# Far tiles of rows scattered one at a time instead of two in flight

## What was changed

Two sends were in flight: tile n waited for tile n-2. They signal two semaphores in turn, `scattered_far` for sends 0, 2, 4 and `scattered_odd` for sends 1, 3, 5. Now tile n waits for tile n-1. Number and size of the sends, their order and their semaphores stay.

```diff
                 for j in range(NA, NT):
-                    if sent > 1:
-                        pool.wait_ge(sem(("scattered_far", "scattered_odd")[sent % 2]), 16 * (sent // 2))
+                    if sent:
+                        pool.wait_ge(sem(("scattered_odd", "scattered_far")[sent % 2]), 16 * ((sent + 1) // 2))
                     send_row("far", 0, k, j, odd=bool(sent % 2))
                     sent += 1
```

## The program it belongs to

```python
x = x + ga * attention(layernorm(x) * (1 + ca) + sa)      # three iterations, rows 0..308 only
h = layernorm(x) * (1 + cb) + sb
topk_probs, topk_idx = top_k(softmax(h @ router_w.T), 2)  # both gates divided by their sum
y = sum_k gate_k * (gelu(h @ w_fc[e_k] + b_fc[e_k]) @ w_proj[e_k] + b_proj[e_k])
x = x + gb * y
# block 1: a decaying recurrence along the rows, then experts again, the best one of eight
```

## Baseline

| | before |
|---|---|
| median time | 457.96 us |
| the profiled execution's own time | 452.0 us |
| its span | 450.3 us |
| granted TensorE clock, mean | 0.737 |
| busy: PE / DVE / ACT / POOL | 299.0 / 302.8 / 171.9 / 171.5 us |
| chain that ended last | PE 41%, DVE 30%, issue 10%, ACT 6%, POOL 5%, DMA 2% |
| scatter of rows (line 589), 48 sends | 49.1 us busy, 1024 ns each |

### One profiled run, no edit

How to read it: one execution, slowest core, us unless ns; L and a number is a source line. 1 busy time by engine, 2 the same in 40 slices (tenths; PEclk the granted TensorE clock), 3 DMA queues, 4 the chain that set the end, 5 groups by cost and what they waited for, 6 DMA issues and landing times.

```text
span 450.3 us, 7419 instructions
## 1 busy us (share of the span) xinstructions
PE 299.0 (66%) x2070; PEld 218.3 (48%) x2071; DVE 302.8 (67%) x859; ACT 171.9 (38%) x331; POOL 171.5 (38%) x281
## 2 busy tenths in 40 slices
PE   2776888679916789786787999307616300599960
PEld 1662226333313232586687999303615300589960
DVE  7587975895779795288726666565988770277850
ACT  1144453216702157252515555747006600345520
POOL 9582870840166700002664455400000077044450
PEclk9885556555965557979989999856875555699995
DMA  2599700000011120011213221594000012323310
GB/s 78 97 366 362 229 3 0 1 1 1 8 47 41 53 32 0 1 34 51 60 48 72 64 66 38 157 307 146 1 1 1 0 59 106 97 69 81 97 48 0
DMA packets 37805, 32.93 MB, mean 73 GB/s; under 512 B 10765, under 2 KB 28770, under 8 KB 37776
## 3 DMA queue, kind: packets, MB, share of 16 engines
q1 hardware_dynamic: 33792, 25.10, 20.0%
q0 software_dynamic: 3936, 7.49, 5.3%
q10 hardware_dynamic: 48, 0.00, 0.0%
HBM read 19.50 MB, written 13.98 MB: 74 GB/s over the span
## 4 chain that ended last, share of the span: by engine, by line
PE 41%; DVE 30%; issue 10%; ACT 6%; POOL 5%; DMA 2%; DVEq 2%; SPq 1%; another core or an unknown queue 1%; POOLq 0%; ACTq 0%
PE ps L1237 9%; PE ps L1248 7%; PE ps L1058 6%; PE ps L1033 5%; PE ps L1053 5%; DVE mx L1765 4%; POOL rows L589 4%; DVE hb L1910 2%; DVE stats L1373 2%; PE ps L1009 2%; PE ps L1080 2%; ACT wide L782 2%; SPq L293 1%; POOL out L601 1%
## 5 line engine op out<-in xcount | busy, mean ns | idle before, releaser
L589 POOL DMA_INDIRECT rows<-token_rows,posu x48 | 49.1, 1024 | 115.1 <-DVE token_rows L1688 73.0
L601 POOL DMA_INDIRECT back<-ys,places x39 | 38.6, 990 | 81.9 <-DVE ys L1921 72.4
L1910 DVE TENSOR_TENSOR hb<-ps,b_in 128x512 f32<-128x512 f32 x62 | 42.5, 686 | 36.6 <-PE ps L1237 31.9
L1248 PE MATMUL ps<-w_out,hg 128*128 x496 | 66.3, 278 | 0.7 <-issue 0.7
L1248 PEld LDWEIGHTS ps<-w_out,hg 128*128 128x128 f32 x496 | 61.0, 194 | 1.1 <-issue 0.9
L871 ACT ACTIVATE hg<-hb 128x512 f32<-128x512 f32 x62 | 39.1, 630 | 36.4 <-DVE hb L1910 23.4
L1765 DVE TENSOR_REDUCE mx<-ps 128x2 f32<-128x512 f32 (+2 forms) x48 | 44.4, 948 | 7.2 <-PE ps L1033 6.6
L1237 PE MATMUL ps<-xsT,w_now 128*128 128x128 f32 x256 | 38.6, 299 | 10.8 <-DVE hb L1910 5.2
L1033 PE MATMUL ps<-feat,qs 64*128 64x281 bf16 (+2 forms) x128 | 33.3, 431 | 14.1 <-DVE mx L1765 10.0
L1237 PEld LDWEIGHTS ps<-xsT,w_now 128*128 128x128 f32 x256 | 34.6, 210 | 12.9 <-issue 8.4
L770 ACT COPY qs<-ps 128x768 bf16<-128x768 bf16 (+1 forms) x21 | 15.3, 728 | 64.4 <-PE ps L1009 38.8
(11 more groups left out here) (388 smaller groups left out, 549.6 us busy)
## 6 DMA issues: line engine op xcount, KB each, us to landing
rows<-blank SPq DMA_DIRECT2D x20, 260.0 KB, 7.3
xs<-rows SPq DMA_DIRECT2D x62, 64.0 KB
w_in<-in_L_ffn_w_fc SPq DMA_DIRECT2D x1, 2048.0 KB, 15.5
w_in<-in_L_ffn_W SPq DMA_DIRECT2D x1, 2048.0 KB, 10.2
rest<-rows SPq DMA_DIRECT2D x23, 65.0 KB
token_rows<-in_L_attn_x SPq DMA_DIRECT2D x1, 832.0 KB, 8.3
wmod<-in_L_wmod SPq DMA_DIRECT2D x2, 384.0 KB, 4.6
rows<-token_rows,posu POOLq DMA_INDIRECT x48
```

Of the source, the lines that this page charges most:

```text
L589: pool.indirect_dma_start(ROWS[l], bass.IndirectOffsetOnAxis(ap=posu[:, k, j:j + 1], axis=0), token_rows[:, j, 0:WIDTH[l]], None).then_inc ...
L601: pool.indirect_dma_start(where, bass.IndirectOffsetOnAxis(ap=target[r] if l else places[:, t, :].bitcast(U32)[:, 0:1], axis=0), ys[:, r, ...
L1248: mm = pe.matmul(ps[:, 6 + c % 2, 0:D], hg[:, c % RING, n * P:(n + 1) * P], w_out[:, bass.ds(e * NB + n, 1), :], start=(n == 0), stop=(n = ...
L1910: v.tensor_tensor(hb[:, c % 2, :].rearrange("p (b t) -> p b t", b=NB), ps[:, c % RING if h_bank(l, t) is None else h_bank(l, t), :].rearra ...
```

## Measured

New time over old: 1.0131, so slower.

| | before | after |
|---|---|---|
| median of 20 runs each | 455.03 us | 458.36 us |
| ratio to before, 95% interval | | 1.0131 [1.0107, 1.0156] |
| span of the profiled execution | 450.3 us | 456.3 us |
| far scatter, first send to first load of a sorted tile | 38.4 us | 72.6 us |
| TensorE's first transpose of a sorted tile | 191.07 us | 196.32 us |

By the ratio the change makes the kernel 1.3% slower, about 6.0 us of 455. The ratio leaves out runs over 1.5% above the fastest of the same kernel, which are nine of the 20 before and none of the 20 after, so that here and in the experiments it need not be the quotient of the two medians, which is 1.0073 or 3.3 us here. Single runs spread from 449.09 to 460.41 us before and from 454.96 to 459.83 us after.

What follows compares the result with a forecast made beforehand. The third attention iteration bounds the kernel, the scatter beside it: 120.84 + 26 x 2.6 + 0.7 = 189.1 us, first load 191.4, 0.5 us late but hidden. Cost between no change and 1 us: 458.5 us, range 455.5 to 464.5.

Steps and rivals of the forecast that it cites:

- The bound: Third attention iteration on TensorE, VectorE and ScalarE sets the end; the far scatter runs beside it with 31.6 us of slack.
- 2.6 us a send, 26 times: GpSimd's far scatter from 120.84 us: each send waits for the previous landing, 2.6 us instead of 1.3, ending at 189.1 us.
- 31.6 us of slack: From SyncE's start of the sorted-tile loads at 159.25 us to TensorE's transpose of xs at 190.86 us.
- lateness in the forecast itself: First sorted-tile load lands at 191.4 us, 0.5 us after TensorE's transpose of xs started.
- The hidden part: VectorE takes the first hidden tile at 196.51 us, TensorE had it ready at 194.1, so 2.4 us of lateness are free.
- The rival that was written down: Far sends land later, 26 x 2.9 us: load 8.3 us late, 2.4 hidden, 464 us; slower by over 1%: 0.25.

Runs made afterwards that it cites:

- the early table load: The change in full, with a one-column gelu on ScalarE before its wait for the first sorted tile: 458.57 us against 454.67 us before, ratio 1.0131.
- two in flight, loads held to the projection: Kernel before, with SyncE's first loads of sorted tiles also waiting for attention's output projection: 456.37 us against 454.89 us, ratio 0.9937.
- two in flight, loads held to the norm: Kernel before, with SyncE's first loads of sorted tiles also waiting for the near rows' layer norm: 460.35 us against 454.89 us, ratio 1.0124.

## Looking back

### Why the time came out 1.3% longer

The forecast was 458.5 us, 0.1% above the 457.96 us of before that it started from, with "between no change and 1 us" as the cost; within 1% of no change was given 0.69, slower by over 1% 0.25. The kernel took 458.36 us, but in the same comparison the kernel before took 455.03 us. So the number was met by luck: the start, a median of three runs, lay 2.9 us too high, and the cost was put too low by 2.8 us (by the medians) to 5.4 us (by the ratio).

- **Main cause: TensorE waits for the first sorted tile.** With one send in flight the 26 sends took 72.6 us instead of 38.4, and TensorE, done with attention, waited 6.27 us for `xs`; its first transpose of a sorted tile followed attention's last transposes by 9.18 us instead of 2.71. With two in flight and only the loads held back to 7.4 us behind those transposes, the kernel was slower by 1.24% [0.61, 1.86], the whole change by 1.31% [1.07, 1.56]. With one in flight in just the first or the second round of 13, the scatter ended in time and the ratios were 0.994 and 0.9996. From attention's last transposes to the end of the traced span it took 269.2 us with the change and 267.9 us with the loads held back, but 261.9 to 264.1 us in the three kernels whose scatter ended in time. The cost sets in behind a threshold and is no price for each send.
- **The bound, right.** The prediction held that the scatter runs beside the path, costs nothing as long as it ends before attention, and would use up about 31 us of slack. The runs with half of the sends in a row bear this out.
- **The step that failed: 2.6 us a send, 26 times.** An undisturbed send did cost 2.57 us: 2.3 us to its landing and 0.27 us of issue. But the prediction took that size for all 26 from one send at the end of the first round and did not ask what would lie beside the later ones, once they were moved by 30 us. From the first send to the loads it took 72.6 us for 68.3, 4.3 us more. One landing took 4.39 us, beside VectorE's scaling of `w_out` and `b_out` (5.7 us), so that from this send to the next it took 4.66 us; with that scaling left out it took 2.62 us, and the loads came 2.2 us sooner. A second landing of 2.92 us lay beside VectorE's long rotations. A third of 3.23 us has no cause that I could show; at the same place, between 178 and 185 us, one or two sends in the kernels without the scaling and with the early table load took 3.2 to 3.3 us up to the next, and a transfer of 0.02 MB on the profile's instruction queue lies in that stretch each time. The Trainium skill, "SBUF — State Buffer", section "SBUF: two separate sides", says that a VectorE instruction in a two-port mode keeps GpSimd from writing the descriptors of its DMAs, and that one with two SBUF inputs gets the shared port pair for its whole length, but only against a GpSimd operation that reads SBUF. The stretched send agrees that GpSimd waits (2.91 us beside two-input multiplies, 0.97 us without them); which of the two it is, and the port itself, no run here singles out.
- **Slack read from one execution.** From the first far send to attention's last transposes it took 67.5 us in the trace before, but 65.4 us after and between 65.0 and 70.2 us in the experiments, whether sends were strung out or not. So the 31.6 us of slack could be 2 us less, and with the change they were. The terms, against the first matmul of a sorted tile at 191.07 us, are 0.4 us of lateness in the forecast itself, 4.3 us of longer sends, 0.9 us of a later first send, 1.2 us of attention ending earlier, less 0.3 us of a faster load: together 6.5 us, as measured. Where attention takes 70.2 us, the same sends would make TensorE only 1.6 us late (an estimate: 72.6 us and the 1.95 us of the load, against 70.2 and 2.71). That may be why the medians lie closer than the ratio says, and why single runs spread over 4.9 us with the change and 11.3 us before; no run here tests it.
- **The hidden part, right at the place where it was read and too large behind it.** The prediction held that 2.4 us of lateness would be hidden, since VectorE's layer norm of the near rows keeps the first bias waiting anyway. It did hide about 2.2 us up to the first bias: with the first transpose 2.8 or 6.5 us late, the bias was 0.55 or 4.4 us late. By the first result only 0.8 to 1.4 us of it were left (1.4 and 5.65 us late). TensorE has its next tiles to do first, and its granted clock stayed at 0.50, the lower level, until 196 us before but until after 200 us with the change; a group of eight input matmuls took 1.92 us at that level and 1.06 us at the higher one.
- **The rival that was written down came nearer to the cost.** "A longer landing" of 2.9 us a send would give 464 us, 1.3% above 457.96. The mean was 2.8 us. But landings were not longer in general; a few sends were, and the rival's 8.3 us of lateness less 2.4 hidden come to 5.9 us, the measured 6.5 less 0.8 to 5.7 us.

How lateness is passed on, all counted from attention's last transposes and against the kernel before:

| kernel | first transpose of a tile | first bias | first result | ratio |
|---|---|---|---|---|
| one in flight in the second round | 0.0 | 0.0 | 0.0 | 0.9996 |
| one in flight in the first round | 0.35 | 0.35 | 0.35 | 0.994 |
| two in flight, loads held to the projection | 2.8 | 0.55 | 1.4 | 0.9937, unclear |
| the change without the scaling | 4.3 | 2.05 | 2.9 | 1.0029 |
| the change | 6.5 | 4.4 | 5.65 | 1.0131 |
| the change, table loaded early | 6.7 | 4.6 | 6.5 | 1.0131 |
| two in flight, loads held to the norm | 7.0 | 4.8 | 5.85 | 1.0124 |

In the second, third and sixth row 0.35 us of each lateness are attention's last transposes themselves (0.90 us for 0.55). The traces lie in order, but by time alone the two small latenesses (2.8 and 4.3 us) can't be told from no cost, since single runs of the kernel before lie from 1.3% below to 2.2% above their median.

### What to carry to other kernels

A serialised transfer with much slack costs nothing until its last landing passes the next reader, and from there half or more of its lateness counts (1.4 of 2.8 us, 5.65 of 6.5 us at the first result): where a forecast ends within 1 us of that edge, the range has to lean to the slow side. Size each repeated step by what will lie beside it at its new place, not by its present neighbours, and take slack from several executions where one is all that a sum of 30 us hangs on. To tell lateness from interference, delay only the load that the reader waits for: that one run decided this case.

### What the runs showed of the hardware

- An indirect send of 128 rows of 520 bytes from SBUF to DRAM was seen to land 2.3 to 2.5 us after it began where nothing disturbed it, whether one or two were in flight, and 0.27 us later the next one started; two in flight gave one each 1.3 us, GpSimd's own 0.97 us and 0.3 us of issue. The Trainium skill, "DMA: Bandwidth & Descriptors", section "Anatomy of one DMA — SWDGE (gpsimd) path", gives about 2.0 us of fixed cost for a DMA of this path; the 2.3 us here, with GpSimd's own 0.97 us in them, are near that.
- The same send took 1.5 to 2.9 us of GpSimd beside VectorE's large multiplies, with the change and with one in flight in the second round alone (1.80, 1.64, 1.86 us), and VectorE was not slowed: its scaling took 4.50 us beside the sends and 4.49 us without. The far scatters traced here hold ten sends of over 1.4 us; each began while such a multiply ran and ended 0.8 to 0.9 us after it, near its usual 0.97 us (each half of the scaling of `w_out` taken as half of its 4.50 us): the one from 171.90 to 173.48 us after the rotation below, the one to 167.53 us after the scaling of `w_out`, whose successor starts at 166.60 us. A send that began at 161.96 us, 0.23 us ahead of the scaling, took 0.97 us.

```profile
171.36 1.28 DVE L1860 SCALAR_TENSOR_TENSOR roty<-rotx,turn,y 128x1024 f32<-128x1024 f32 x1
```

- TensorE ran its first sorted tiles at a granted clock of 0.50 in every one of these kernels. The windows show it (stretch, length, busy time and count of PE, PEld, DVE, ACT, POOL, then the clock, DMA share, GB/s), one of the kernel before and then three of the kernel after: the clock was back at 0.99 from 196 to 198 us before, and only in the window from 200 to 202 us after.

```profile
196.00:198.00 2.00, 1.19 (x11) 0.98 (x10) 1.83 (x4) 0.90 (x3) 0.00 (x0) 0.99 0.15 37
...
198.00:200.00 2.00, 2.00 (x12) 2.00 (x11) 0.34 (x1) 0.53 (x2) 0.00 (x0) 0.50 0.86 73
200.00:202.00 2.00, 2.00 (x13) 2.00 (x13) 1.10 (x3) 1.97 (x3) 0.00 (x0) 0.61 0.14 33
202.00:204.00 2.00, 2.00 (x21) 2.00 (x20) 1.39 (x3) 2.00 (x6) 0.00 (x0) 1.00 0.14 34
```
